# Two-layer transformer stack: layer normalisation moved from GpSimd to VectorE, a re-ordered first unit, the last sum in halves

## The chip, the cores and the metric

The kernel runs on one core of one Trainium2 chip. The metric is the device time of one execution in microseconds (us), as the median over several runs. The core has five engines with queues of their own, synchronised by semaphores: TensorE (PE), VectorE (DVE), ScalarE (ACT), GpSimd (POOL) and SyncE (SP), the last of which only issues transfers here.

## What is computed

The input x is 8 x 512 x 128 (batch, sequence, width), float32. Two attention layers with 16 heads of width 8 follow each other, each with a feed-forward step after it:

```python
x = x + attn_a(layernorm(x), WQ, WK, WV, WO)        # causal softmax, scale 1/sqrt(8)
x = x + ffn(layernorm(x), W_r, W_k, W_v, mu_r, mu_k)
x = x + attn_b(layernorm(x), W_q, W_k, W_v, W_o)    # rotary q, k; causal softmax, scale 1/sqrt(128)
x = x + ffn(layernorm(x), W_r, W_k, W_v, mu_r, mu_k)

def ffn(x, ...):            # x_prev: x one position later, zero first
    xr = mu_r * x + (1 - mu_r) * x_prev
    xk = mu_k * x + (1 - mu_k) * x_prev
    return sigmoid(xr @ W_r.T) * (square(relu(xk @ W_k.T)) @ W_v.T)
```

layernorm subtracts the mean over the width and divides by sqrt(variance + 1e-5).

## The kernel before

A unit is one batch element in one layer: 16 units, 0 to 7 of the first layer, 8 to 15 of the second. All of x stays in SBUF (`x_sb`), a unit's sequence as four tiles of 128 rows. Each engine's program is written out by hand as a loop over bodies u = -3 to 17 (`body`, one per engine), each with four slots s = 0 to 3 of twelve steps i; in body u the engine works on several units at once, at different distances. Semaphores hold the engines together; there is no planner, and every engine runs its list strictly in this order.

The main work of slot s in body u: pass 1 of unit u and head group s (L346, one matmul for each head and query tile, 48 rows of split bfloat16 terms), the row maxima by VectorE (`row_max`, L683), then two slots later pass 2 (L362), which forms the scores again with the maxima subtracted, the exponentials by ScalarE (`exps`, L531), the causal mask on the diagonal blocks by GpSimd (`mask`, L858), and the product with V (`times_v`, L378). Pass 1 and pass 2 each have a ring of three PSUM banks. GpSimd splits the maxima of a group into three bfloat16 parts (`split_max`, L843 to L850), TensorE transposes them (round max_t, L417), ScalarE copies them (L575), and four transfers put them beside the terms (`put_max`, L298).

Between these, one shared PSUM bank serves the other products, in the order of the table ROUNDS (step, name, unit offset, index): each takes the bank when the one before is taken out (`bank_before`). xn_t (L399) transposes the normalised input of unit u+2; qproj, kproj (L406) and vproj (L411) project it; onat and attn_t bring attention's output into shape; oproj (L437) ends attention; fx_t (L443) transposes the normalised feed-forward input of unit u-2, fk (L450), fr (L458) and fv (L465) are its three products. ScalarE's `take` empties the bank for most of them.

A normalisation is spread over three engines. VectorE makes the statistics (`stats` L698, `mean_var` L706), GpSimd 1/sqrt(variance + eps) (`inv_std`, L867 and L869) and then (x - mean) * rstd, four tiles of 128 x 128 (`normalise`, L878); that happens in slot 0, steps 7 and 8, for the input of unit u+2 (xn[0]), and in slot 1, step 6, for the feed-forward input of unit u-2 (xn[1]). `add_attn` (L739) makes that input, x_mid, in slot 1, step 1.

q and k are turned into three bfloat16 terms each: ScalarE's `cast_part` (L606, L609) and GpSimd's `rest` (L908, L910) in turns, then `send_terms` (L276, to DRAM) and `fetch_terms` (L286, back in the layout of pass 1). Units 8 to 15 are rotated before that: VectorE multiplies by the cosine (`rotate_cos`, L751), GpSimd by the sine and adds (`rotate`, L895 and L899, slot 0, step 10 of the body before), and ScalarE's first casts, in slot 1, step 1, wait for it (`rope_done`). ScalarE's copy of xn_t comes behind them in its list, at step 2.

At the start, VectorE and GpSimd set constants (L659 to L666, L816 to L828), and TensorE, ScalarE, VectorE and SyncE's later part wait for all ten `setup` counts; VectorE waits also for the whole first batch element (`x_in[0]`, L667). At the end `use_gate` (L759) forms the gated product, GpSimd adds x_mid (`add_ffn`, L918), and one transfer (L322) writes each batch element out.

## Time and profile before

| | us |
|---|---|
| median of three runs | 781.04 |
| lowest and highest | 780.31, 785.73 |
| the profiled execution | 781.0 |
| its span, first to last instruction | 779.3 |
| mean granted TensorE clock in it | 0.919 of full speed |

The span is what the profile's times refer to (0 is its start); the rest of the execution's time lies around it. Busy times say how long an engine had an instruction in work; for TensorE they are modelled, so that a busy TensorE may also be waiting inside. A wait in brackets behind an instruction is the idle time of its engine just before it and what ended it.

### The profile page before, as it was taken

How to read it: one execution, taken by the hardware profiler on the slowest of the kernel's cores; microseconds unless marked ns; L12 is line 12 of the kernel's file. 1: busy time of each engine (PE TensorE's matmuls, PEld its weight loads, DVE VectorE, ACT ScalarE, POOL GpSimd, SP SyncE). 2: the span in 40 equal slices, each digit the busy share in tenths (PEclk: the TensorE clock that was granted, in tenths of full speed). 3: DMA queues.
4: the chain of work that ended last, by engine and by line, in shares of the span. 5: the costliest groups of instructions: out<-in, count | busy, mean ns of one | idle time of the engine just before them, and what ended most of it. 6: DMA issues, size and time to landing. Idle time of an engine off the chain costs nothing.

```text
span 779.3 us, 16852 instructions
## 1 busy us (share of the span) xinstructions
PE 665.1 (85%) x5440; PEld 300.7 (39%) x5440; DVE 530.1 (68%) x2427; ACT 498.3 (64%) x1073; POOL 499.1 (64%) x829
## 2 busy tenths in 40 slices
PE   2489898989898998979797997979799798989855
PEld 0123343434343444434343443434344343434333
DVE  3187785968678695959587694867769486777220
ACT  1247876877777786767576675767677586666710
POOL 7254757485857667685948768495786848554522
PEclk9999998999899999999798897979999797999975
DMA  6422313113131313223132322303232221310200
GB/s 199 141 77 70 124 43 112 55 51 116 41 106 44 123 44 124 70 94 80 43 103 70 124 70 94 77 25 124 69 124 71 94 76 46 104 42 24 83 13 13
DMA packets 52375, 62.36 MB, mean 80 GB/s; under 512 B 5056, under 2 KB 38720, under 8 KB 52160
## 3 DMA queue, kind: packets, MB, share of 16 engines
q1 hardware_dynamic: 52288, 61.30, 26.9%
q8 instruction: 43, 0.70, 0.4%
q14 instruction: 44, 0.36, 0.2%
HBM read 29.03 MB, written 27.26 MB: 72 GB/s over the span
## 4 chain that ended last, share of the span: by engine, by line
PE 52%; DVE 16%; POOL 15%; issue 6%; SPq 4%; ACT 4%; DMA 4%; POOLq 0%; ACTq 0%; DVEq 0%
PE pv L378 12%; PE p L346 10%; DVE spill L683 9%; POOL xn L878 7%; PE shared L450 7%; PE p L362 5%; PE shared L406 4%; PE shared L458 4%; SPq L298 3%; DMA aug<-nmax_t 3%; POOL rstd L869 2%; PE shared L411 2%; PE shared L443 2%; PE shared L465 2%; DVE bn L698 2%
## 5 line engine op out<-in xcount | busy, mean ns | idle before, releaser
L683 DVE CUSTOM_DVE_ANT_0 spill<-p,causal 128x128 bf16<-128x128 f32 (+3 forms) x1024 | 443.0, 485 | 183.2 <-PE p L346 180.7
L531 ACT ACTIVATE probs<-p 128x512 f32<-128x512 f32 (+2 forms) x768 | 364.3, 525 | 81.1 <-PE p L362 76.2
L346 PE MATMUL p<-aug 48*128 48x128 bf16 (+3 forms) x1024 | 242.3, 323 | 16.5 <-DMA aug<-terms 8.7
L362 PE MATMUL p<-aug 51*128 51x512 bf16 (+3 forms) x1024 | 235.4, 319 | 7.3 <-DMA aug<-nmax_t 6.3
L858 POOL TENSOR_SCALAR_AFFINE_SELECT probs<-probs 128x512 f32<-128x512 f32 x256 | 161.2, 637 | 97.4 <-ACT probs L531 97.3
L378 PE MATMUL pv<-probs,v_aug 128*32 128x512 f32 (+3 forms) x2048 | 198.0, 460 | 0.0
L346 PEld LDWEIGHTS p<-aug 48*128 48x128 bf16 x1024 | 71.6, 97 | 206.6 <-DVE rmax L683 123.4
L683 DVE DVE_READ_ACCUMULATOR2_ANT rmax<- 128x1 f32 x1024 | 84.5, 83 | 0.0
L362 PEld LDWEIGHTS p<-aug 51*128 51x128 bf16 x1024 | 72.8, 97 | 25.7 <-DMA aug<-nmax_t 10.8
L378 PEld LDWEIGHTS pv<-probs,v_aug 128*32 128x32 f32 x2048 | 41.2, 110 | 56.7 <-issue 48.1
L450 PE MATMUL shared<-fx,w_mix 128*128 128x512 f32 x64 | 52.3, 965 | 3.9 <-ACT fx L584 3.0
L918 POOL TENSOR_TENSOR x_sb<-gated,x_mid 128x512 f32<-128x512 f32 x16 | 20.6, 1286 | 50.1 <-DVE gated L759 50.1
L878 POOL TENSOR_SCALAR xn<-x_sb,mv,rstd 128x128 f32<-128x128 f32 x64 | 50.6, 803 | 1.7
L878 POOL TENSOR_SCALAR xn<-x_mid,mv,rstd 128x128 f32<-128x128 f32 x64 | 50.0, 794 | 1.7
L417 PE MATMUL shared<-ident_b,nmax_p 128*12 128x128 bf16 x256 | 25.4, 223 | 27.2 <-ACT xn_t L548 24.9
L406 PE MATMUL shared<-xn_t,w_all 128*128 128x512 f32 x64 | 40.7, 721 | 5.6 <-ACT xn_t L548 3.0
L584 ACT COPY fx<-shared 128x512 f32<-128x512 f32 x16 | 9.4, 588 | 50.8 <-PE shared L443 50.8
L575 ACT COPY nmax_t<-shared 12x512 bf16<-12x512 bf16 x64 | 36.3, 568 | 8.6 <-PE shared L417 8.5
L443 PE MATMUL shared<-ident,xn 128*128 128x128 f32 x64 | 15.1, 379 | 28.4 <-POOL xn L878 28.4
L908 POOL TENSOR_TENSOR qk_rest<-qk_rot,parts 128x512 f32<-128x512 f32 x32 | 37.0, 1158 | 3.4 <-ACT parts L606 3.4
L417 PEld LDWEIGHTS shared<-ident_b,nmax_p 128*12 128x12 bf16 x256 | 15.8, 88 | 60.1 <-POOL nmax_p L849 32.4
L867 POOL TENSOR_TENSOR ve<-mv,eps_t 128x4 f32<-128x4 f32 x32 | 6.4, 199 | 49.9 <-DVE mv L706 49.9
(65 smaller groups left out, 694.5 us busy)
## 6 DMA issues: line engine op xcount, KB each, us to landing
aug<-terms SPq DMA_DIRECT2D x128, 192.0 KB, 3.5
terms<-parts SPq DMA_DIRECT2D x32, 384.0 KB, 3.1
terms<-parts SPq DMA_DIRECT2D x32, 256.0 KB, 3.2
terms<-parts SPq DMA_DIRECT2D x32, 128.0 KB, 3.1
aug<-nmax_t SPq DMA_DIRECT2D x256, 3.0 KB
qk_sw<-qk SPq DMA_DIRECT2D x16, 256.0 KB, 3.7
x_sb<-in_x SPq DMA_DIRECT2D x8, 256.0 KB, 5.8
out<-x_sb SPq DMA_DIRECT2D x8, 256.0 KB, 3.0
```

The source lines that it names most:

```text
L346: last = pe.matmul(out[:, n_, :], aug[row:row + TERM_ROWS, 0, pair, qt * P:(qt + 1) * P], aug[row:row + TERM_ROWS, 1, pair, 0:length], sta ...
L362: last = pe.matmul(p2[:, i % RING, m * width:(m + 1) * width], aug[row:row + AUG_ROWS, 1, pair, kt * P:(kt + 1) * P], aug[row:row + AUG_RO ...
L378: last = pe.matmul(pv[OW * j:OW * (j + 1), kt * P:SEQ], v_operand(v, kt, g, j), probs[g % 2][:, j, P_OFF[kt]:P_OFF[kt] + SEQ - kt * P], st ...
L406: last = pe.matmul(shared[:, :], weight(v, w), xn_t[v % 2][:, :], start=True, stop=True)
L417: last = pe.transpose(shared_b[0:4 * PARTS, tile_t(t)], nmax_p[:, t, :, :, :].rearrange("p a b k -> p (a b k)"), ident_b[:, :])
L450: last = pe.matmul(shared[:, :], w_mix[:, 1, old, :], fx[:, 1 - old:1 - old + SEQ], start=(old == 0), stop=(old == 1))
L531: act.activation(dst, src, ACT.Exp).then_inc(exp_done, 1)
L575: act.copy(nmax_t[:, :], shared_b[0:4 * PARTS, 0:SEQ]).then_inc(taken[name], 1)
L683: last = dve.tensor_tensor_reduce(out=spill[:, g % 2, GH * P * (qt * (qt + 1) // 2) + j * length:GH * P * (qt * (qt + 1) // 2) + (j + 1) * ...
L858: pool.affine_select(out=blk, in_=blk, compare_op=ALU.is_ge, fill=0.0, base=0, pattern=[[0, GH], [1, P]], channel_multiplier=-1).then_inc( ...
L878: pool.tensor_scalar(xn[which][:, t * P:(t + 1) * P], x[:, t * P:(t + 1) * P], mv[which][:, t, 0:1], rstd[which][:, t:t + 1], ALU.subtract ...
L908: pool.tensor_tensor(qk_rest[:, half], qk_rot[:, half], parts[:, 0, side, :], ALU.subtract).then_inc(rest0, 1)
```

## The change

Seven things change.

1. `normalise` runs on VectorE, at the same places of the order (slot 0, step 8; slot 1, step 6); GpSimd keeps `inv_std`. VectorE waits on `ln_rstd` for it.
2. `add_attn`, `stats` and `mean_var` of the feed-forward input move one step earlier in slot 1; `rotate_cos` of side 0 moves from step 5 to step 1 of slot 3.
3. In the order of the shared bank xn_t moves from step 3 to 2 of slot 1 and fr from step 3 to 1 of slot 2; ScalarE's second cast moves behind its copy of xn_t, and its taking of fr one step earlier.
4. First unit: x arrives as four tile loads with a semaphore each; the fills of `aug` and `v_aug` move behind the first mean and the first rstd (semaphore `operands_set`), and `setup` counts six steps; unit 0's `rest` runs on VectorE (`first_rest`).
5. `send_terms` waits for each side's parts on its own, in all units.
6. ScalarE makes one exponential of a single element ahead of everything.
7. Last unit: the sum of gated and x_mid runs on VectorE in two halves, each with an output transfer of its own.

```diff
 ROUNDS = [
     [(3, "vproj", 0, 0), (4, "max_t", -1, 3), (6, "attn_t", -2, 0), (10, "oproj", -2, 0)],
-    [(3, "xn_t", 2, 0), (4, "max_t", 0, 0), (9, "fx_t", -2, 0), (11, "fk", -2, 0)],
-    [(3, "fr", -2, 0), (4, "max_t", 0, 1), (8, "fv", -2, 0), (11, "qproj", 2, 0)],
+    [(2, "xn_t", 2, 0), (4, "max_t", 0, 0), (9, "fx_t", -2, 0), (11, "fk", -2, 0)],
+    [(1, "fr", -2, 0), (4, "max_t", 0, 1), (8, "fv", -2, 0), (11, "qproj", 2, 0)],
...
-        SETUP = 10
+        SETUP = 6
...
-            load_x(0, x_in[0])
+            for t in range(TILES):
+                sp.dma_start(x_sb[:, t * DM:(t + 1) * DM], xr[0][:, t, :]).then_inc(x_tile[t], 16)
...
-                sp.wait_ge(part0, due(sp, (v + 1) * 2))
-                sp.wait_ge(part1, due(sp, (v + 1) * 2))
-                sp.wait_ge(part2, due(sp, (v + 1) * 2))
...
-                for side, t0, n, part, step in TERM_RUNS:
+                for at, (side, t0, n, part, step) in enumerate(TERM_RUNS):
+                    if at % PARTS == 0:
+                        sp.wait_ge(part0, v * 2 + side + 1)
+                        sp.wait_ge(part1, v * 2 + side + 1)
+                        sp.wait_ge(part2, v * 2 + side + 1)
...
+            b = BATCH - 1
+            for n in range(2):
+                sp.wait_ge(x_half, n + 1)
+                at = b * SEQ + n * (SEQ // 2)
+                sp.dma_start(orr[b][:, 2 * n:2 * n + 2, :],
+                             x_sb[:, at:at + SEQ // 2].rearrange("p (t d) -> p t d", d=DM)).then_inc(out_done, 16)
...
+            act.wait_ge(warm_set, 1)
+            act.activation(warm[:, 1:2], warm[:, 0:1], ACT.Exp)
             act.wait_ge(setup, SETUP)
...
                             if i == 1:
                                 cast_part(u + 1, 0, 0)
-                                cast_part(u + 1, 0, 1)
                             if i == 2:
                                 take(u + 2, "xn_t", 0)
+                                cast_part(u + 1, 0, 1)
...
-                            if i == 2:
+                            if i == 1:
                                 take(u - 2, "fr", 0)
...
-            for par in range(2):
-
-                ones = slice(HALF * par + HALF // 2, HALF * (par + 1))
-                dve.memset(aug[ones, 1, :, :].rearrange("p a n -> p (a n)").bitcast(F32), TWO_MINUS_ONES).then_inc(setup, 1)
-            dve.wait_ge(x_in[0], 16)
...
                 last.then_inc(ln_mv[which], 1)
+                if v == 0 and which == 0:
+                    for par in range(2):
+
+                        ones = slice(HALF * par + HALF // 2, HALF * (par + 1))
+                        dve.memset(aug[ones, 1, :, :].rearrange("p a n -> p (a n)").bitcast(F32), TWO_MINUS_ONES).then_inc(operands_set, 1)
...
+            def normalise(v, which, x, t):
+
+                if not active(v):
+                    return
+                if t == 0:
+                    dve.wait_ge(ln_rstd[which], v + 1)
+                    dve.wait_ge(made["fx_t" if which else "xn_t"], v)
+                dve.tensor_scalar(xn[which][:, t * P:(t + 1) * P], x[:, t * P:(t + 1) * P], mv[which][:, t, 0:1],
+                                  rstd[which][:, t:t + 1], ALU.subtract, ALU.mult).then_inc(ln_done[which], 1)
...
+            def first_rest(v, k, side):
+
+                if v != 0:
+                    return
+                half = slice(side * SEQ, (side + 1) * SEQ)
+                dve.wait_ge((part0, part1)[k], due(dve, v * 2 + (side + 1)))
+                if k == 0:
+                    dve.tensor_tensor(qk_rest[:, half], qk_rot[:, half], parts[:, 0, side, :], ALU.subtract).then_inc(rest0, 1)
+                else:
+                    dve.tensor_tensor(parts[:, 2, side, :], qk_rest[:, half], parts[:, 1, side, :],
+                                       ALU.subtract).then_inc(part2, 1)
...
+                if v == UNITS - 1:
+                    dve.wait_ge(taken["fv"], UNITS)
+                    for n in range(2):
+                        half = slice(n * (SEQ // 2), (n + 1) * (SEQ // 2))
+                        dve.tensor_tensor(x_at(v + BATCH)[:, half], gated[:, half], x_mid[:, half], ALU.add).then_inc(x_half, 1)
...
+                            if i == 8:
+                                first_normalise(u + 2, 0)
...
                         if s == 1:
-                            if i == 1:
+                            if i == 0:
                                 add_attn(u - 2)
-                            if i == 2:
+                            if i == 1:
                                 stats(u - 2, 1, x_mid, 0)
...
-                            if i == 3:
+                            if i == 2:
                                 mean_var(u - 2, 1)
+                            if i == 6:
+                                normalise(u - 2, 1, x_mid, 0)
...
+                                first_rest(u + 1, 0, 0)
...
                         if s == 3:
+                            if i == 1:
+                                rotate_cos(u + 2, 0)
...
-                            if i == 5:
-                                rotate_cos(u + 2, 0)
...
-            pool.memset(v_aug[:, :, :, :, :, :], 0.0).then_inc(zeroed, 1)
-            pool.wait_ge(zeroed, 4)
-            for side in range(2):
-                pool.memset(v_aug[:, :, :, :, 2 * side, DH:HW], 1.0).then_inc(setup, 1)
+            pool.wait_ge(zeroed, 3)
...
                 pool.tensor_tensor(rstd[which][:, :], ve[which][:, :], mhalf[:, :], ALU.pow).then_inc(ln_rstd[which], 1)
+                if v == 0 and which == 0:
+                    pool.memset(v_aug[:, :, :, :, :, :], 0.0).then_inc(zeroed, 1)
+                    pool.wait_ge(zeroed, 4)
+                    for side in range(2):
+                        pool.memset(v_aug[:, :, :, :, 2 * side, DH:HW], 1.0).then_inc(operands_set, 1)
...
-                if not active(v):
+                if not active(v) or v == UNITS - 1:
                     return
                 pool.wait_ge(taken["fv"], due(pool, v + 1))
                 pool.tensor_tensor(x_at(v + BATCH), gated[:, :], x_mid[:, :], ALU.add).then_inc(x_ready, 1)
...
-                                normalise(u - 2, 1, x_mid, 0)
...
```

## Rows read from the trace of the kernel before

**Rows 1.** The profile's page, first part: busy time, share of the span, instructions.

```profile
PE 665.1 (85%) x5440; PEld 300.7 (39%) x5440; DVE 530.1 (68%) x2427; ACT 498.3 (64%) x1073; POOL 499.1 (64%) x829
```

**Rows 2.** The chain that ended last, by line, over the whole span.

```profile
by line: PE pv L378 12.5%; PE p L346 9.7%; DVE spill L683 8.7%; POOL xn L878 7.2%; PE shared L450 6.7%; issue 5.6%; PE p L362 5.3%; PE shared L406 4.3%; PE shared L458 3.8%; SPq L298 3.1%; DMA aug<-nmax_t 2.6%; POOL rstd L869 2.4%; PE share
```

**Rows 3.** The waits: who for whom, us in total, times, longest.

```profile
PE shared L443 <- POOL xn L878: 28.4, 16, 6.9
...
PE shared L417 <- ACT xn_t L548: 24.9, 8, 3.5
```

**Rows 4.** Windows by body: start:end, length, busy per engine, PEclk, DMA, GB/s.

```profile
109.60:152.10 42.50, 39.44 (x343) 18.39 (x341) 32.06 (x151) 30.76 (x68) 28.42 (x51) 0.92 0.26 77
...
320.70:364.80 44.10, 39.06 (x341) 17.65 (x341) 33.39 (x153) 31.08 (x68) 33.04 (x53) 0.96 0.30 86
...
638.80:684.10 45.30, 39.76 (x344) 18.42 (x339) 32.41 (x150) 30.11 (x66) 29.85 (x50) 0.89 0.32 92
```

**Rows 5.** The timeline of TensorE, slot 1 of three bodies: start, length.

```profile
252.78 0.66 PE L443 MATMUL shared<-ident,xn 128*128 128x128 f32 x4 [2.53 <-POOL xn L878]
...
341.43 1.96 PE L450 MATMUL shared<-fx,w_mix 128*128 128x512 f32 x4 [0.41 <-ACT fx L584]
...
764.14 3.75 PE L450 MATMUL shared<-fx,w_mix 128*128 128x512 f32 x4 [0.85 <-ACT fx L584]
```

**Rows 6.** Windows inside a full body (first) and a rotating one (others).

```profile
254.20:257.70 3.50, 3.42 (x6) 1.20 (x8) 0.91 (x4) 2.13 (x5) 3.50 (x5) 0.55 0.39 112
...
471.80:476.30 4.50, 3.88 (x33) 1.43 (x33) 2.83 (x10) 2.98 (x7) 4.32 (x7) 0.56 0.02 6
...
476.30:481.90 5.60, 5.51 (x14) 2.25 (x14) 1.31 (x4) 2.67 (x6) 5.60 (x7) 0.50 0.26 71
```

**Rows 7.** The lines: groups of equal instructions, busy us, mean ns.

```profile
L450 PE MATMUL shared<-fx,w_mix 128*128 128x512 f32 x64 | 52.3, 965 | 3.9 <-ACT fx L584 3.0
...
L878 POOL TENSOR_SCALAR xn<-x_mid,mv,rstd 128x128 f32<-128x128 f32 x64 | 50.0, 794 | 1.7
...
L807 DVE TENSOR_SCALAR w_mix<-w_ffn,mu 128x128 f32<-128x128 f32 x2 | 0.6, 286 | 0.0
...
L809 DVE TENSOR_SCALAR w_v<-w_ffn 128x128 f32<-128x128 f32 x1 | 0.2, 223 | 0.0
```

**Rows 8.** The timeline of a rotating body: GpSimd, ScalarE, TensorE.

```profile
460.85 3.21 POOL L878 TENSOR_SCALAR xn<-x_sb,mv,rstd 128x128 f32<-128x128 f32 x4
...
464.62 2.37 POOL L895 TENSOR_TENSOR qk_rest<-qk_sw,rope 128x1024 f32<-128x1024 f32 x1
...
467.13 2.36 POOL L899 TENSOR_TENSOR qk_rot<-qk_rot,qk_rest 128x1024 f32<-128x1024 f32 x1
...
461.55 1.75 ACT L531 ACTIVATE probs<-p 128x384 f32<-128x384 f32 x4
...
469.58 1.14 ACT L606 CAST parts<-qk_rot 128x512 bf16<-128x512 f32 x2 [3.92 <-POOL qk_rot L899]
...
471.83 0.38 PE L417 MATMUL shared<-ident_b,nmax_p 128*12 128x128 bf16 x4 [3.50 <-ACT xn_t L548]
```

**Rows 9.** The timeline of the first unit: VectorE, TensorE, ScalarE, SyncE.

```profile
3.70 1.76 DVE L666 MEMSET aug<- 32x2048 f32 x1 [0.48 <-DMA x_sb<-in_x]
...
6.10 0.87 DVE L698 BATCH_NORM_STATS2 bn<-x_sb 128x6 f32<-128x128 f32 x4 [0.63 <-POOL causal L827]
...
12.25 1.09 PE L399 MATMUL shared<-ident,xn 128*128 128x128 f32 x4 [12.25 <-POOL xn L878]
...
13.45 1.28 ACT L548 ACT_TABLE_LOAD   x1 [13.45 <-PE shared L399]
...
26.30 3.85 SPq L276 DMA_DIRECT2D terms<-parts  x6
```

**Rows 10.** One line, L751: durations, smallest, median, largest, in ns.

```profile
L751 DVE TENSOR_TENSOR qk_rot<-qk,rope x16: 686/687/852, 314.2 to 644.5; 128x512 f32<-128x512 f32 x16
```

**Rows 11.** The timeline of GpSimd at the end.

```profile
775.30 1.26 POOL L918 TENSOR_TENSOR x_sb<-gated,x_mid 128x512 f32<-128x512 f32 x1 [5.52 <-DVE gated L759]
```

More of the change, by code:

```diff
@@ L122, in build @@
         spill = sb("spill", [P, 2, GH * P_LEN], BF16)
+        warm = sb("warm", [P, 2])
         eps_t = sb("eps_t", [P, TILES])
@@ L165, in build @@
         x_in = [sem(f"x_in{i}") for i in range(3)]
+        x_tile = [sem(f"x_tile{t}") for t in range(TILES)]
+        operands_set, warm_set = sem("operands_set"), sem("warm_set")
         w_all_in, const_in, rope_in = sem("w_all_in"), sem("const_in"), sem("rope_in")
@@ L282, in fetch_terms @@
                 sp.wait_ge(terms_out, due(sp, (v + 1) * (16 * len(TERM_RUNS))))
+                if v == 0 and g == 0:
+                    sp.wait_ge(operands_set, 4)
                 sp.wait_ge(p2_full, due(sp, (v - 1) * (P2_UNITS * GROUPS) + P2_UNITS * (g + 1)))
@@ L319, in _ @@
             orr = out_d.rearrange("b (t p) d -> b p t d", p=P)
-            for b in range(BATCH):
+            for b in range(BATCH - 1):
                 sp.wait_ge(x_ready, 2 * BATCH + b + 1)
                 sp.dma_start(orr[b], x_sb[:, b * SEQ:(b + 1) * SEQ].rearrange("p (t d) -> p t d", d=DM)).then_inc(out_done, 16)
-            sp.wait_ge(out_done, 16 * BATCH)
+            b = BATCH - 1
[4 more added lines that the diff above has]
+                             x_sb[:, at:at + SEQ // 2].rearrange("p (t d) -> p t d", d=DM)).then_inc(out_done, 16)
+            sp.wait_ge(out_done, 16 * (BATCH + 1))
         @block.tensor
@@ L335, in pass1 @@
                     return
+                if u == 0 and g == 0 and i == 0:
+                    pe.wait_ge(operands_set, 4)
                 if i == 0:
@@ L563, in take @@
                 elif name == "vproj":
+                    if v == 0:
+                        act.wait_ge(operands_set, 4)
                     act.wait_ge(pv_full, due(act, (v - 1) * GROUPS))
@@ L658, in _ @@
         def _(dve):
+            dve.memset(warm[:, 0:1], 0.0).then_inc(warm_set, 1)
             dve.memset(fx[:, 0:1], 0.0).then_inc(setup, 1)
@@ L711, in first_stats @@
                     return
+                if v == 0:
+                    dve.wait_ge(x_tile[t], 16)
                 if t == 0:
-                    if isinstance(v, int) and v < 3:
+                    if 0 < v < 3:
                         dve.wait_ge(x_in[v], 16 if v < 2 else 16 * (BATCH - 2))
@@ L772, in body @@
                                 rotate_cos(u + 1, 1)
+                            if i == 8:
+                                first_normalise(u + 2, 0)
+                                first_normalise(u + 2, 1)
+                                first_normalise(u + 2, 2)
+                                first_normalise(u + 2, 3)
                         if s == 1:
+                            if i == 0:
+                                add_attn(u - 2)
                             if i == 1:
-                                add_attn(u - 2)
-                            if i == 2:
                                 stats(u - 2, 1, x_mid, 0)
@@ L780, in body @@
                                 stats(u - 2, 1, x_mid, 3)
-                            if i == 3:
+                            if i == 2:
                                 mean_var(u - 2, 1)
+                            if i == 6:
+                                normalise(u - 2, 1, x_mid, 0)
+                                normalise(u - 2, 1, x_mid, 1)
+                                normalise(u - 2, 1, x_mid, 2)
+                                normalise(u - 2, 1, x_mid, 3)
+                                first_rest(u + 1, 0, 0)
+                            if i == 8:
+                                first_rest(u + 1, 0, 1)
+                            if i == 10:
+                                first_rest(u + 1, 1, 0)
                         if s == 2:
+                            if i == 0:
+                                first_rest(u + 1, 1, 1)
                             if i == 8:
@@ L869, in inv_std @@
                 pool.tensor_tensor(rstd[which][:, :], ve[which][:, :], mhalf[:, :], ALU.pow).then_inc(ln_rstd[which], 1)
-            def normalise(v, which, x, t):
-                if not active(v):
-                    return
-                if t == 0:
-                    pool.wait_ge(ln_rstd[which], due(pool, v + 1))
-                    pool.wait_ge(made["xn_t" if which == 0 else "fx_t"], due(pool, v))
-                pool.tensor_scalar(xn[which][:, t * P:(t + 1) * P], x[:, t * P:(t + 1) * P], mv[which][:, t, 0:1],
-                                   rstd[which][:, t:t + 1], ALU.subtract, ALU.mult).then_inc(ln_done[which], 1)
-            def first_normalise(v, t):
-                if active(v):
-                    normalise(v, 0, x_at(v), t)
+                if v == 0 and which == 0:
[3 more added lines that the diff above has]
+                        pool.memset(v_aug[:, :, :, :, 2 * side, DH:HW], 1.0).then_inc(operands_set, 1)
             def rotate(v, step):
@@ L901, in rest @@
             def rest(v, k, side):
-                if not active(v):
+                if not active(v) or v == 0:
                     return
@@ L913, in add_ffn @@
             def add_ffn(v):
-                if not active(v):
+                if not active(v) or v == UNITS - 1:
                     return
```

13 lines of the change are left out of this document (4 added, 9 removed).

## The prediction

> **What bounds the kernel now.** I read the page's first part, the chain that ended last, the waits, and then single stretches. By the page TensorE is busy for 85% of the span, VectorE for 68%, GpSimd for 64% [rows 1]: a kernel near TensorE's end, in which an edit of GpSimd's work should pay little. The chain says otherwise: GpSimd's normalising line L878 holds 7.2% of it and the inverse deviation L869 another 2.4% [rows 2], though GpSimd idles a third of the time. The reader should see there a latency, not a load: TensorE stands until GpSimd has finished. The waits name two such places [rows 3]. TensorE idles 28.4 us, 16 times and at most 6.9, before the transposes L443 of the normalised feed-forward input, and 24.9 us, 8 times and at most 3.5, before the transposes L417 of the row maxima, until ScalarE has copied xn_t.
>
> The windows by body [rows 4] split the 16 units in two. Five bodies without rotation last 320.7 - 109.6 = 211.1 us together, 42.2 each; the eight that also rotate the next unit's q and k last 684.1 - 320.7 = 363.4, 45.4 each. VectorE is busy for only 32.1, 33.4 and 32.4 us in the three shown: it has room on average, if not at every place.
>
> The first place in close view [rows 5]: TensorE idles 2.53 us, then L443 starts at 252.78. The fk product L450 follows, and in its window (254.2 to 257.7) the granted clock is 0.55, near the lower of the two levels, 1.2 GHz, after that idle stretch [rows 6]. In a body where the clock held, the four L450 matmuls took 1.96 us [rows 5]. All sixteen groups took 52.3 us [rows 7] where 16 x 1.96 = 31.4 would do: 20.9 us go to a low clock after a wait.
>
> The second place, in a rotating body [rows 8]: GpSimd normalises the next unit's input for 3.21 us from 460.85, then, behind a mask, rotates in two steps from 464.62 to 467.13 + 2.36 = 469.5; ScalarE waits 3.92 us for that before its casts (469.58, two in 1.14 us), and only behind them copies xn_t, for which TensorE's L417 has waited 3.50 us at 471.83. Here too the clock falls behind the wait: 0.50 in the window from 476.3 [rows 6].
>
> **The change part by part.** The profiled execution took 781.0 us with a span of 779.3, so 1.7 lie outside; the median of the three runs is 781.04, the same. All terms are taken off 781.0.
>
> *What a normalisation costs on VectorE.* Before shows no tensor_scalar there with two per-partition scalars. The nearest row is L807 with one, same 128x128 float32 shape: 286 ns, and 223 ns with a constant, L809 [rows 7]. Four bn_stats of the same width finish in 0.87 us back to back [rows 9], so four normalisations take about 0.88 us, 0.2 a tile, where GpSimd takes 4 x 0.794 = 3.2 [rows 7]. From below 0.15, four in 0.6, if the second scalar is free and the pace is L809's; from above GpSimd's own 0.8 a tile. I take 0.2, the row of the same engine, operation and shape.
>
> *Feed-forward normalisation (slot 1, step 6).* POOL still makes rstd, now fed one step earlier; VectorE normalises 2.3 us faster (3.2 less 0.9). Add_attn, stats and mean_var each move up one step, which offsets the delay that the other normalisation puts in front of them. In the full bodies the wait of 2.53 ends, and the smaller ones of the rotating bodies too. In the last unit no other work stands beside it: of the longest wait, 6.9 us, only the 2.3 goes. So 28.4 - 6.9 + 2.3 = **23.8 us**; from below half of it, if rstd is still awaited.
>
> *Clock.* Of the 20.9 us at L450, 1.8 belong to the last unit, where TensorE idles in turns and L450 takes 3.75 us [rows 5]. Of the other 19.1 I take **17 us**, since some pauses remain (0.41 us before L450 even in the good case [rows 5]); bounds 8 and 19. What else slows between (0.56 in the window from 471.8 [rows 6]) I leave in the next term.
>
> *Rotating bodies.* Without its 3.21 us GpSimd could rotate 3.2 earlier, but the mask before the rotation waits for the exponentials: the first of four that start at 461.55 [rows 8] must end, about 462.0 (a quarter of 1.75 us on), then the mask takes about 0.6 (464.62 less 460.85 + 3.21). Rotation at 462.7 rather than 464.6: 1.9 us. The second of the two casts, half of 1.14, now comes behind the xn_t copy: 0.5 more. So 2.4 or 2.5 of 3.5 us, eight times: **19.5 us**. What is late next is the same chain, about 1 us of it, and GpSimd's split of the maxima close behind. In the window from 471.8 to 476.3, between L417 and L443, TensorE is busy for 3.88 of 4.5 us at a clock of 0.56 [rows 6]: I add 0.5 us a body, **4 us** (0 to 8).
>
> *VectorE's new load.* Sixteen units x 8 tiles x 0.2 = 25.6 us. In the full bodies that makes 32.1 + 1.6 = 33.7 us in a body of some 39, in the rotating ones 35 in 41: below TensorE. But at step 8 of slot 0 row maxima run back to back and TensorE follows them through a ring of three banks, so a part lands on the path; in slot 1 it lies in TensorE's transposes. I charge **5 us** (0 to 25.6). The waits that VectorE gains are on ln_rstd; behind them stand the row maxima of step 7 on, for which TensorE waits in turn. Moving fr two steps up and xn_t one changes order, not work; fr then starts behind k_relu, about where the TensorE queue gets there anyway: nothing, 0 to 0.5 us a body either way.
>
> *First unit.* The statistics now wait for four tile loads and six small set-up steps, not for all set-up: they ran at 6.10, behind GpSimd's causal mask [rows 9]. Four issues of about 0.5 us put the last load at 2.8; landing by 5 (estimate: the whole 256 KB, issued from 0.8 on, had landed before 6.10; with the same 5.3 us it would be 8.1). Then mean and variance to 5.4. But the two memsets of aug, 0.48 + 1.76 us each [rows 9], now sit between, to 9.9, so rstd is hidden and normalisation ends near 10.8: L399 starts 1.4 us before its 12.25. The table load, 1.28 us between L399 and the copy [rows 9], moves to the start. The rests go from GpSimd to VectorE, where a product of the same size, L751, takes 0.69 [rows 10], and the q side is sent without the k side: of six issues in 3.85 us [rows 9] two fall ahead of the old start, 1.3 us. 1.4 + 1.3 + 1.3 = **4.0 us** (0 to 5.5). Everything behind has set-up done long before; the loads of later batches only start earlier. Bodies 0 and 1 lose GpSimd's 3.2 us before their casts and rests: **2 us** (0 to 4).
>
> *Last sum.* GpSimd's add takes 1.26 us [rows 11]; VectorE's two halves about 0.4 each, the first half's transfer issued during the second. The end of the second issue is what counts: **0.4 us**, 0 to 0.8.
>
> Sum: 23.8 + 17 + 19.5 + 4 + 4 + 2 + 0.4 - 5 = 65.7; 781.0 - 65.7 = **715.3 us**.
>
> A rule that speaks against this. In the trace L751, with both operands in SBUF, takes 0.69 us mostly and 0.85 at most [rows 10], the longer ones beside GpSimd's normalisation: a hindrance of 0.16 us, not a wait for the other's whole instruction. The Trainium skill (SBUF — State Buffer, "Who interferes with whom") says that VectorE and GpSimd share a pair of ports, that tensor_scalar in a two-port mode takes it, and that the second to issue fully blocks. By that rule the time would be that of the fourth case below; the 0.85 does not bear full blocking out, and L807's 286 ns against L809's 223 reads as the slower mode, outside the rule, though no GpSimd work ran beside either.
>
> **The rivals.** *VectorE on the path, clock still low.* All 25.6 us of normalising land in row maxima that pace TensorE, and half of the clock term stays away: +20.6 + 8.5 = 744.4. For it: row maxima are back to back in slots 3 and 0. Against: 33 of 42 us busy.
> *More than forecast.* The rotation chain gives all of its 24.9 (+5.4), the clock all (+2), VectorE's cost is hidden (+5), bodies 0 and 1 give 4 (+2): 701.
> *Nothing moves.* rstd, still on GpSimd behind masks and maxima, comes so late that VectorE merely waits where TensorE did: only first unit and end, 4.4 us, remain, 777. Against: GpSimd loses 128 x 0.79 = 101 of its 499 us.
> *Slower.* Each normalisation on VectorE waits out a GpSimd instruction. After the change those average (499.1 - 101) / (829 - 128) = 0.57 us; 128 x 0.57 = 73 us on VectorE's row-maxima path, 788. It decides from 65.7 / 128 = 0.51 us of waiting a tile on. For it: rotations of 2.36 us stand beside slot 0's step 8. Against: the 0.16 us above.
>
> **How the numbers follow.** Forecast 0.62 (own range 703 to 730), VectorE on the path 0.22, more 0.10, nothing 0.02, slower 0.04. The range 698 to 745 takes in the first three but for their tails. About 1%, 8 us, is what a measurement here can tell from no change; the first three cases lie far beyond: faster 0.94, same 0.02, slower 0.04.
>
> **What would show it.** Right: normalisations of about 0.28 us on VectorE; TensorE's wait before L443 gone but for the last units; L417's wait under 1.5 us; L450 near 1.96; bodies near 39 and 41 us; the transposes L399 of the first unit near 10.8, its first pass-1 matmul 4 us earlier than before. Wrong: L450 still at 3.75 with no wait before it, VectorE waiting on rstd, or normalisations that stretch beside GpSimd.

## The result and the profile after

The changed kernel takes 789.49 us as the median of six runs (785.9 to 791.99), the kernel before beside it 781.84 (780.14 to 785.73): ratio 1.0087, 95% interval 1.0055 to 1.0119. I forecast 715.3 with a range of 698 to 745: the kernel is slower by 0.9% where I expected it to be faster by 8%. The profiled execution took 788.71 us, its span is 786.6 (before 779.3), its mean granted clock 0.916 (before 0.919). Line numbers below are those of the changed kernel: its normalisation is L763, the row maxima L698, pass 1 L361, the transposes of the feed-forward input L458 (L443 before), the first product behind them L465 (L450 before), the transposes of the maxima L432 (L417 before).

The page's first part, which answers to [rows 1]:

```profile
PE 664.7 (85%) x5440; PEld 300.2 (38%) x5440; DVE 617.3 (78%) x2562; ACT 499.2 (63%) x1074; POOL 400.9 (51%) x696
```

GpSimd has lost 98 us, as planned. VectorE has gained 87, where 128 normalisations at my 0.2 us would be 25.6. The groups of instructions by line say which:

```profile
L763 DVE TENSOR_SCALAR xn<-x_sb,mv,rstd 128x128 f32<-128x128 f32 x64 | 51.1, 864 | 1.5 <-POOL rstd L937 1.5
...
L763 DVE TENSOR_SCALAR xn<-x_mid,mv,rstd 128x128 f32<-128x128 f32 x64 | 39.6, 679 | 3.1 <-POOL rstd L937 3.0
...
L465 PE MATMUL shared<-fx,w_mix 128*128 128x512 f32 x64 | 50.9, 941 | 2.0 <-ACT fx L603 1.5
```

The second number behind the bar is the mean of one: 864 and 679 ns, of the order of the 794 that GpSimd took itself [rows 7]. A mean hides the spread, so the next view is this line's durations, smallest, median and largest:

```profile
L763 DVE TENSOR_SCALAR xn<-x_sb,mv,rstd x64: 327/466/2375, 9.3 to 621.0; 128x128 f32<-128x128 f32 x64
L763 DVE TENSOR_SCALAR xn<-x_mid,mv,rstd x64: 331/661/1209, 121.2 to 772.0; 128x128 f32<-128x128 f32 x64
```

The same instruction on the same shape takes from 327 to 2375 ns. The longest is as long as a rotation step on GpSimd. The timeline of a full body (slot 1, first) and of a rotating body (slot 0 and what follows) shows why. A full body is one without rotation.

```profile
251.14 1.16 POOL L966 TENSOR_TENSOR qk_rest<-qk_rot,parts 128x512 f32<-128x512 f32 x1
251.75 2.92 DVE L763 TENSOR_SCALAR xn<-x_mid,mv,rstd 128x128 f32<-128x128 f32 x4
252.25 0.64 POOL L926 TENSOR_SCALAR_AFFINE_SELECT probs<-probs 128x512 f32<-128x512 f32 x1
252.85 1.15 POOL L966 TENSOR_TENSOR qk_rest<-qk_rot,parts 128x512 f32<-128x512 f32 x1
...
254.73 0.91 PE L458 MATMUL shared<-ident,xn 128*128 128x128 f32 x4 [2.10 <-DVE xn L763]
...
256.48 2.91 PE L465 MATMUL shared<-fx,w_mix 128*128 128x512 f32 x4
...
472.21 1.75 ACT L548 ACTIVATE probs<-p 128x384 f32<-128x384 f32 x4
...
473.58 2.34 POOL L953 TENSOR_TENSOR qk_rest<-qk_sw,rope 128x1024 f32<-128x1024 f32 x1
473.63 5.50 DVE L763 TENSOR_SCALAR xn<-x_sb,mv,rstd 128x128 f32<-128x128 f32 x4
476.06 2.40 POOL L957 TENSOR_TENSOR qk_rot<-qk_rot,qk_rest 128x1024 f32<-128x1024 f32 x1
...
479.88 0.37 PE L361 MATMUL p<-aug 48*128 48x128 bf16 x2 [5.43 <-DVE rmax L698]
```

Four normalisations take 1.11 us where GpSimd is idle (so from 39.67) and 5.50 from 473.63, begun 0.05 us behind the first rotation step and ended at 479.13, behind the second (476.06 + 2.40 = 478.46). The row maxima stand behind them in VectorE's order, and TensorE idles 5.43 us for a maximum. In the full body the four take 2.92 us, the transposes wait as before, and L465 behind them has 2.91 us where 1.96 would do at the full clock [rows 5].

Taken one by one in the trace, 79 of the 128 normalisations begin while a GpSimd instruction runs, take 466 ns or more, and end 0.08 to 0.09 us behind the end of that instruction. Another 47 take 327 to 350 ns, and two in the first unit, beside the fills of `v_aug`, take 496 and 691. Here is one of the longest, alone in its stretch, with the rotation step that it met:

```profile
329.78 2.34 POOL L953 TENSOR_TENSOR qk_rest<-qk_sw,rope 128x1024 f32<-128x1024 f32 x1
329.83 2.38 DVE L763 TENSOR_SCALAR xn<-x_sb,mv,rstd 128x128 f32<-128x128 f32 x1
```

The rotation step ends at 332.12, the normalisation at 332.21.

TensorE's waits, against [rows 3]; the last line is the wait for the maxima in the kernel before:

```profile
PE p L361 <- DVE rmax L698: 47.9, 23, 5.4
PE shared L458 <- DVE xn L763: 26.1, 15, 4.8
...
PE shared L432 <- ACT xn_t L565: 0.3, 1, 0.3
```

```profile
PE p L346 <- DVE rmax L683: 5.4, 19, 0.8
```

The wait for ScalarE's copy is gone (24.9 us before), the one before the feed-forward's transposes is nearly what it was (28.4), and 47.9 us for the maxima are new (5.4 in the kernel before). The windows by body, against [rows 4], begin with the first full body, the first rotating one and the last rotating one. By their edges the five full bodies last 323.8 - 107.2 = 216.6 us, 43.3 each (42.2 before), and the seven rotating ones from there to 658.2 last 334.4, 47.8 each (45.4 before). The last, with four normalisations only, is 1.3 us shorter than before. What lies behind it lasts 786.6 - 702.2 = 84.4 us in place of 779.3 - 684.1 = 95.2; only two of the twelve normalisations there stand still, and the granted clock of that stretch is 0.90 in place of 0.84:

```profile
107.20:150.00 42.80, 39.10 (x342) 18.02 (x340) 35.89 (x159) 31.02 (x68) 22.40 (x43) 0.96 0.25 76
...
323.80:371.90 48.10, 41.03 (x342) 18.54 (x340) 41.01 (x163) 30.94 (x68) 27.56 (x45) 0.89 0.28 79
...
658.20:702.20 44.00, 38.89 (x334) 18.06 (x332) 34.87 (x148) 29.64 (x65) 25.94 (x43) 0.88 0.32 92
```

### The profile page after: what moved, and what is told of

It is laid out like the page before. It is cut to its first block, busy times and chain, and to the rows that moved or that the text cites. A ratio compares the mean times of both kernels' runs of the same rounds, so it can differ in the third digit from the quotient of the medians.

```text
span 786.6 us, 16875 instructions
## 1 busy us (share of the span) xinstructions
PE 664.7 (85%) x5440; PEld 300.2 (38%) x5440; DVE 617.3 (78%) x2562; ACT 499.2 (63%) x1074; POOL 400.9 (51%) x696
## 4 chain that ended last, share of the span: by engine, by line
PE 61%; DVE 22%; issue 6%; ACT 4%; SPq 3%; DMA 2%; POOL 1%; ACTq 0%; DVEq 0%; POOLq 0%
PE pv L393 16%; PE p L361 12%; DVE xn L763 11%; DVE spill L698 8%; PE shared L465 6%; PE p L377 6%; PE shared L421 5%; PE shared L473 4%; SPq L305 3%; PE shared L426 2%; PE shared L441 2%; DMA aug<-nmax_t 2%; PE shared L480 2%; PE shared L432 2%; PE shared L414 1%
## 5 line engine op out<-in xcount | busy, mean ns | idle before, releaser
L698 DVE CUSTOM_DVE_ANT_0 spill<-p,causal 128x128 bf16<-128x128 f32 (+3 forms) x1024 | 440.0, 485 | 116.8 <-PE p L361 101.3
L361 PE MATMUL p<-aug 48*128 48x128 bf16 (+3 forms) x1024 | 240.6, 319 | 60.9 <-DVE rmax L698 47.9
L926 POOL TENSOR_SCALAR_AFFINE_SELECT probs<-probs 128x512 f32<-128x512 f32 x256 | 163.9, 645 | 126.8 <-ACT probs L548 126.7
L393 PE MATMUL pv<-probs,v_aug 128*32 128x512 f32 (+3 forms) x2048 | 200.2, 464 | 0.0
L361 PEld LDWEIGHTS p<-aug 48*128 48x128 bf16 x1024 | 71.2, 96 | 244.8 <-DVE rmax L698 122.6
L698 DVE DVE_READ_ACCUMULATOR2_ANT rmax<- 128x1 f32 x1024 | 84.0, 82 | 0.0
L465 PE MATMUL shared<-fx,w_mix 128*128 128x512 f32 x64 | 50.9, 941 | 2.0 <-ACT fx L603 1.5
L763 DVE TENSOR_SCALAR xn<-x_sb,mv,rstd 128x128 f32<-128x128 f32 x64 | 51.1, 864 | 1.5 <-POOL rstd L937 1.5
L968 POOL TENSOR_TENSOR parts<-qk_rest,parts 128x512 bf16<-128x512 f32 x30 | 34.6, 1155 | 32.2 <-ACT parts L628 30.6
L900 POOL CAST nmax_p<-rmax 128x16 bf16<-128x16 f32 x64 | 13.6, 212 | 64.8 <-DVE rmax L698 64.8
L763 DVE TENSOR_SCALAR xn<-x_mid,mv,rstd 128x128 f32<-128x128 f32 x64 | 39.6, 679 | 3.1 <-POOL rstd L937 3.0
L473 PEld LDWEIGHTS shared<-w_mix,fx 128*128 128x128 f32 x256 | 29.8, 191 | 17.2 <-ACT k_relu L607 17.2
L458 PE MATMUL shared<-ident,xn 128*128 128x128 f32 x64 | 13.0, 338 | 26.1 <-DVE xn L763 26.1
```

Source lines behind the costliest of these rows:

```text
L361: last = pe.matmul(out[:, n_, :], aug[row:row + TERM_ROWS, 0, pair, qt * P:(qt + 1) * P], aug[row:row + TERM_ROWS, 1, pair, 0:length], sta ...
L393: last = pe.matmul(pv[OW * j:OW * (j + 1), kt * P:SEQ], v_operand(v, kt, g, j), probs[g % 2][:, j, P_OFF[kt]:P_OFF[kt] + SEQ - kt * P], st ...
L465: last = pe.matmul(shared[:, :], w_mix[:, 1, old, :], fx[:, 1 - old:1 - old + SEQ], start=(old == 0), stop=(old == 1))
L473: last = pe.matmul(shared[:, tile_t(t)], fx[:, at:at + P], w_mix[:, 0, old, :], start=(old == 0), stop=(old == 1))
L698: last = dve.tensor_tensor_reduce(out=spill[:, g % 2, GH * P * (qt * (qt + 1) // 2) + j * length:GH * P * (qt * (qt + 1) // 2) + (j + 1) * ...
L763: dve.tensor_scalar(xn[which][:, t * P:(t + 1) * P], x[:, t * P:(t + 1) * P], mv[which][:, t, 0:1], rstd[which][:, t:t + 1], ALU.subtract, ...
```

## The experiments

Theory behind the first four: a normalisation on VectorE and an instruction on GpSimd exclude each other, and the one that comes second stands still until the other ends. Rivals: the operation is just slow there, another part of the change costs the time, or a form with other operands is free of it.

**GpSimd stands aside** (in `inv_std`, all units but the first):

```diff
                 pool.tensor_tensor(rstd[which][:, :], ve[which][:, :], mhalf[:, :], ALU.pow).then_inc(ln_rstd[which], 1)
+                if v:
+                    pool.wait_ge(ln_done[which], (v + 1) * TILES)
```

> Edit: as the changed kernel, but GpSimd, behind each rstd, waits until VectorE has normalised, so that no GpSimd instruction runs beside a normalisation. Theory (exclusive access: a normalisation on VectorE stands still until the GpSimd instruction that runs beside it has ended): four normalisations take 1.1 us everywhere, as they do in the first unit where GpSimd is idle, instead of up to 5.5; TensorE's wait of 5.4 us at the start of slot 1 in the rotating bodies falls below 2; rotating bodies go from 48 to about 44 us, the full ones from 43.3 to about 41: 735 to 755 us. Rival one (plain load: the four instructions are slow by themselves, or VectorE is simply too full): 2 to 5 us for four remain, time 785 or more. Rival two (the re-ordered bank and casts cost the time): four take 1.1 us but the time stays at 780 or more.

Measured: 747.9 us, ratio 0.955 (0.9502 to 0.9597). GpSimd has more waiting to do and nothing else has changed, yet the kernel gains 41.6 us on the changed one. The lines:

```profile
L763 DVE TENSOR_SCALAR xn<-x_mid,mv,rstd 128x128 f32<-128x128 f32 x64 | 19.6, 370 | 3.1 <-POOL rstd L937 3.0
L763 DVE TENSOR_SCALAR xn<-x_sb,mv,rstd 128x128 f32<-128x128 f32 x64 | 17.9, 348 | 1.5 <-POOL rstd L937 1.5
```

```profile
PE p L361 <- DVE rmax L698: 14.7, 23, 1.3
```

90.7 us of VectorE have become 37.5, and TensorE's wait for maxima has gone from 47.9 to 14.7. The operation is not slow; it stood still.

**Another form, two operands in SBUF:**

```diff
-                dve.tensor_scalar(xn..., x..., mv[which][:, t, 0:1], rstd[which][:, t:t + 1], ALU.subtract, ALU.mult)
+                dve.scalar_tensor_tensor(out=xn..., in0=x..., scalar=mv[which][:, t, 0:1],
+                                         in1=rstd[which][:, t:t + 1].broadcast_to([P, P]),
+                                         op0=ALU.subtract, op1=ALU.mult)
```

> Edit: as the changed kernel, but the normalisation is a scalar_tensor_tensor with rstd broadcast as a second operand in SBUF instead of a tensor_scalar with two per-partition scalars; the same arithmetic. Theory in its narrow form (only the tensor_scalar form takes the exclusive access; L751 with two operands showed 0.85 against 0.69 us beside GpSimd): about 0.3 us each, at most 0.5 beside GpSimd, four in 1.2 to 1.6; 730 to 755 us. In its wide form (every VectorE instruction with a second stream from SBUF waits out GpSimd): four still take up to 5 us in the rotating bodies, 780 to 795. Rival (plain load or order): no less than 780 with short normalisations.

Measured: 795.24 us, ratio 1.0172 (1.0116 to 1.0228).

```profile
L763 DVE SCALAR_TENSOR_TENSOR xn<-x_sb,mv,rstd 128x128 f32<-128x128 f32 x64 | 53.5, 894 | 1.5 <-POOL rstd L938 1.5
L763 DVE SCALAR_TENSOR_TENSOR xn<-x_mid,mv,rstd 128x128 f32<-128x128 f32 x64 | 39.7, 678 | 3.0 <-POOL rstd L938 3.0
```

It stands still as long: this other operation, which reads two tensors from SBUF, is no way out.

**The change without the move** (normalisation back on GpSimd, everything else kept; the fill of `v_aug` behind the first of them):

> Edit: as the changed kernel, but the eight normalisations of a unit are back on GpSimd, at the places of the kernel before; all other edits stay. Theory (the move alone costs the time): the other edits gain, 2 to 3 us in the first unit and little elsewhere, 772 to 780. Rival two (re-ordering costs): 786 or more.

Measured: 773.32 us, ratio 0.9873 (0.9815 to 0.993). The other edits gain about 8 us.

**The move without the rest of the change** (the kernel before, `normalise` on VectorE at the same steps as after):

> Edit: the kernel before with nothing but the eight normalisations of a unit moved to VectorE, at the same steps; order, first unit and last sum as before. Theory (exclusive access): normalisations of up to 2.4 us beside the rotation, rotating bodies about 48 us, 785 to 800. Rival two (re-ordering costs): the move alone shows the forecast gain, 720 to 760.

Measured: 811.87 us, ratio 1.0375 (1.0324 to 1.0426): the move alone costs 30 us. Its lines have 855 and 805 ns. 30 - 8 is 22, and the whole change costs 8: the parts do not add up. One difference is in the lines: in the whole change, where `mean_var` comes a step earlier, the feed-forward normalisation takes 679 ns, not 805. What that is worth in time was not tried.

**GpSimd stands aside in slot 0 only** (`if v and which == 0`):

> GpSimd stands aside for the first normalisation of a unit (slot 0) alone; the second (slot 1) runs beside GpSimd's rests and masks again. Theory (a normalisation costs the path what it stands still, each place by itself): the rotating bodies keep most of their gain (5.50 us for four back to 1.11), the full bodies lose theirs (their four in slot 1 take 2.9 us again), and the time is 760 to 772 us, between the 748 us with the wait in both places and the 789 us with none. Rival (slot 0 alone is what matters, slot 1's stall is hidden): 750 us or less. Second rival (slot 1 alone matters): 780 us or more.

Measured: 773.68 us, ratio 0.9916 (0.9887 to 0.9945), 16 us below the changed kernel and 26 above the run with both waits; the 772 at the end of the expected range was just passed. The waits tell the two places apart:

```profile
PE shared L458 <- DVE xn L763: 26.8, 15, 4.8
...
PE p L361 <- DVE rmax L698: 14.7, 23, 1.3
```

Slot 0 made the new wait for maxima (47.9 to 14.7). Slot 1 holds the wait before the feed-forward's transposes (26.8, still all there; 8.3 with both waits) and with it the clock: L465 has 52.5 us here, 43.5 with both.

**A form with a running sum.** Each normalisation also writes the sum of what it computes to a column nobody reads. In this form the second operation belongs to the sum alone, so this kernel's normalised values lack the factor rstd.

```diff
-                                  rstd[which][:, t:t + 1], ALU.subtract, ALU.mult)
+                                  rstd[which][:, t:t + 1], ALU.subtract, ALU.mult, accum_out=ln_sum[:, t:t + 1])
```

> The changed kernel with one thing different: each normalisation also sums its output into a column that nobody reads (the accumulating form of tensor_scalar); GpSimd has no added wait. Theory (only a form of the instruction that takes the port VectorE shares with GpSimd stands still, and the accumulating form does not take it): a normalisation takes 0.3 to 0.5 us beside GpSimd's masks, rests and rotations, none over 1 us, the maxima of slot 1 are no longer late by 5.4 us, and the time is 735 to 752 us. Rival (any normalisation on VectorE stands still beside GpSimd, whatever its form): means of 0.68 and 0.86 us as in the changed kernel, and a time of 785 to 800 us.

Measured: 722.01 us, ratio 0.9257 (0.9206 to 0.9307), 13 us below the expected range, with no wait added to GpSimd. The fences show the page's first part, the durations of the line, the group of the first feed-forward product (L466 here), the wait for ScalarE's copy (L433 here), and windows of three bodies (full, rotating, rotating):

```profile
PE 638.6 (89%) x5440; PEld 291.3 (41%) x5440; DVE 569.2 (79%) x2690; ACT 498.6 (69%) x1074; POOL 399.5 (56%) x696
```

```profile
L764 DVE TENSOR_SCALAR_CACHE_REDUCE xn<-x_sb,mv,rstd x64: 399/401/404, 9.3 to 558.6; 128x128 f32<-128x128 f32 x64
...
L764 DVE TENSOR_SCALAR_CACHE_REDUCE xn<-x_mid,mv,rstd x64: 395/402/407, 121.2 to 703.3; 128x128 f32<-128x128 f32 x64
```

```profile
L466 PE MATMUL shared<-fx,w_mix 128*128 128x512 f32 x64 | 34.6, 666 | 1.9 <-ACT fx L604 1.5
```

```profile
PE shared L433 <- ACT xn_t L566: 2.0, 6, 0.4
```

```profile
186.60:226.30 39.70, 37.67 (x342) 17.56 (x340) 34.16 (x165) 30.98 (x68) 22.26 (x43) 1.00 0.27 82
...
468.90:509.10 40.20, 38.12 (x342) 17.64 (x340) 35.33 (x170) 30.78 (x68) 27.45 (x45) 1.00 0.34 94
...
386.10:428.60 42.50, 40.38 (x342) 18.20 (x340) 35.66 (x171) 31.28 (x68) 27.74 (x46) 0.92 0.32 89
```

395 to 407 ns, beside rotations, rests and masks alike: nothing stands still, though a single instruction is slower than the 327 of the other form alone. The windows give the price of the clock as well: two rotating bodies of one kernel, VectorE busy for 35.3 and 35.7 us, differ by 2.3 us, with a granted clock of 1.00 and 0.92.

**Twice the instructions in that form**, subtraction and multiplication apart (nothing left out):

```diff
+                dve.tensor_scalar(xn..., x..., mv[which][:, t, 0:1], 0.0, ALU.subtract, ALU.add, accum_out=...)
...
+                dve.tensor_scalar(xn..., xn..., rstd[which][:, k:k + 1], 0.0, ALU.mult, ALU.add, accum_out=...)
```

> Each normalisation in two summing instructions, the subtraction and then the multiplication, so that VectorE does the whole of it in the form that does not stand still, with twice the instructions of the run with one summing form (722 us, whose output lacks the factor of the reciprocal deviation): 256 in place of 128, some 0.48 us each, 61 us of VectorE's time more than in that run. Theory (VectorE's own time is mostly covered, standing still was what cost): a quarter to a half of the added time reaches the end, 737 to 752 us. Rival (VectorE's time is on the path in full, so that moving the work there costs what it takes whatever its form): 722 + 61 = 783 us, 775 or more. Second rival (fully covered): 728 us or less.

Measured: 772.75 us, ratio 0.9888 (0.9849 to 0.9927): 51 us more than with one. Both the theory (752 at most) and its rivals missed. An instruction with one per-partition scalar took 343 ns rather than 401, so only 94.5 - 54.6 = 40 us were added to this line, and VectorE's busy time rose by 32; the kernel lost more than VectorE did. So VectorE's own time is not mostly covered here, as that theory had it. The page's first part and a wait:

```profile
PE 664.6 (87%) x5440; PEld 299.0 (39%) x5440; DVE 601.0 (78%) x2946; ACT 500.4 (65%) x1074; POOL 400.2 (52%) x696
```

```profile
PE p L363 <- DVE rmax L700: 32.0, 23, 2.6
```

TensorE does the same work in 664.6 us of busy time in place of 638.6. That is 26 us in which it has work but runs slower, at a mean clock of 0.929 in place of 0.972; the rest is in its waits for maxima (18.7 to 32.0) and for the feed-forward input (9.4 to 23.4).

**The first normalisation earlier, GpSimd standing aside:**

```diff
 VectorE, slot 0:  first_normalise(u + 2, 0..3) at i == 6, was i == 8
 GpSimd, slot 0:   inv_std(u + 2, 0) at i == 5, was i == 7
```

> GpSimd still stands aside during every normalisation after the first, as in the run with that wait, but the first normalisation's variance and its four instructions are issued earlier (GpSimd's half at step 5 of slot 0, VectorE's at step 6 in place of step 8), in a stretch in which GpSimd has nothing to do. Theory (what the wait gave back is held by GpSimd's late start): the 3.43 us for which GpSimd waited ahead of each mask and rotation go, the rotation starts about 2 us earlier, the rotating bodies shorten from 44.4 to some 43 us, and the time is about 738 us (730 to 744). Rival (the rotation is not late for anyone, the path of a rotating body runs through the maxima and TensorE): the wait goes and the time stays at 748 us (745 to 751). Second rival: the earlier normalisation delays a maximum on VectorE by 1.1 us in each body and the time is over 751 us.

Measured: 736.7 us, ratio 0.9461 (0.9405 to 0.9516), as the theory has it. GpSimd's longest wait for a normalisation fell from 3.4 to 1.8 us, TensorE's wait for maxima from 14.7 to 4.5.

**The second one earlier too:**

```diff
 VectorE, slot 1:  normalise(u - 2, 1, x_mid, 0..3) at i == 4, was i == 6
 GpSimd, slot 1:   inv_std(u - 2, 1) at i == 3, was i == 6
```

> The run with the first normalisation moved early (736.7 us), and the second one as well: its variance is made by GpSimd right behind the maxima of slot 1 (step 3, ahead of the mask, in place of step 6) and its four instructions run on VectorE at step 4 in place of step 6; GpSimd still stands aside during all eight. Theory (the feed-forward's transposes, L458, still wait for these four, 18.5 us over the run, and GpSimd's rests queue behind the wait): the transposes' wait falls below 8 us, and the time is about 729 us (724 to 734). Rival (the transposes then wait for ScalarE or for their own place in TensorE's order, and a maximum of slot 1 is late instead): 735 to 742 us.

Measured: 766.29 us, ratio 0.9824 (0.9774 to 0.9875), 30 us worse than the run before it, a miss of both. The wait that I aimed at did fall, from 8.3 to 4.8 us. The rival's mechanism came instead, a late maximum, at a far higher price. TensorE in slot 1 of a full body, first in this run, then in the run before:

```profile
210.20 0.39 PE L361 MATMUL p<-aug 48*128 48x512 bf16 x1 [1.22 <-DVE rmax L698]
...
211.36 0.66 PE L458 MATMUL shared<-ident,xn 128*128 128x128 f32 x4
...
212.86 3.29 PE L465 MATMUL shared<-fx,w_mix 128*128 128x512 f32 x4 [0.22 <-ACT fx L603]
```

```profile
204.69 0.65 PE L458 MATMUL shared<-ident,xn 128*128 128x128 f32 x4 [0.28 <-DVE xn L763]
...
206.19 1.96 PE L465 MATMUL shared<-fx,w_mix 128*128 128x512 f32 x4
```

A pause of 1.22 us in place of 0.28 stands 2.7 us ahead of L465, and the four matmuls take 3.29 us in place of 1.96; the granted clock is 0.50, the lower level of 1.2 GHz, from 213 to 215. Over the run TensorE's busy time is 660.6 us against 638.8, and L465 has 52.3 against 41.6. So some 22 of the 31.5 us by which the profiled span grew are clock; TensorE's idle time grew by the other 10.

**The first one earlier again**, the second left where it was:

```diff
 VectorE, slot 0:  mean_var(u + 2, 0) at i == 1, was 4;  first_normalise(u + 2, 0..3) at i == 4, was 6
 GpSimd, slot 0:   inv_std(u + 2, 0) ahead of split_max(u - 1, 3) at i == 2, was 5;  the wait for ln_done behind split_max
```

> The run with the first normalisation moved early (736.7 us), moved on once more: VectorE's mean and variance at step 1 of slot 0 (from 4), its four instructions at step 4 (from 6), GpSimd's share of it ahead of the maxima of slot 0 (step 2, from 5), and GpSimd stands aside behind those maxima. The second normalisation stays where it was. Theory (in a rotating body the masks and the rotation still start 2 us late behind the first normalisation, ScalarE's casts and copy of the transposed input end late with it, and TensorE pauses 2.2 us before the maxima's transposes, L432, after which it sometimes gets half the clock at the feed-forward's first product): the masks start 2 us earlier, the wait of L432 for the copy falls from 15.9 us to under 6, and the rotating bodies go from 41.4 and 44.1 us by turns to 40 to 41 us: 720 us (714 to 728). Rival (an earlier normalisation makes an early maximum of slot 0 late, as the second one did to a maximum of slot 1, and TensorE's clock falls there): 740 to 765 us.

Measured: 723.9 us (721.46 to 733.86), ratio 0.9265 (0.918 to 0.9349). This version leaves nothing out and beats both kernels. Its windows (full, rotating), one group, and two waits:

```profile
187.75:227.04 39.29, 37.52 (x342) 17.57 (x340) 33.65 (x161) 31.02 (x68) 22.24 (x42) 1.00 0.28 84
387.30:428.30 41.00, 38.05 (x343) 17.58 (x341) 34.90 (x163) 30.92 (x68) 27.43 (x44) 1.00 0.34 92
```

```profile
L465 PE MATMUL shared<-fx,w_mix 128*128 128x512 f32 x64 | 36.2, 692 | 4.0 <-ACT fx L603 3.8
```

```profile
PE shared L432 <- ACT xn_t L565: 11.7, 8, 1.7
...
PE p L361 <- DVE rmax L698: 3.8, 10, 1.0
```

The rotating bodies are 41.0 us as expected and keep the full clock; the wait for the copy fell less than I wrote (15.9 to 11.7, not under 6).

## Why the prediction was wrong

The failed step is the price of a normalisation on VectorE, "0.2 a tile", and with it the paragraph that set the exclusion aside on L751's 0.16 us of hindrance [rows 10]. Alone, four take 1.11 us, so 0.28 a tile, not far off; in the changed kernel the 128 took 90.7 us in place of 25.6, since most of them stood still until a GpSimd instruction ended. L751 was no fair row for it: it is another operation, and what it met was a GpSimd normalisation of 0.79 us, not a rotation step of 2.4. There it was read rightly: where it took 0.85 us, it began 0.13 us into one and ended 0.19 behind its end, while waiting that one out and then taking its own 0.69 would be 1.35 us. Why it came off so lightly is not tested.

The Trainium skill (SBUF — State Buffer, "Who interferes with whom") says that tensor_scalar can take the port pair shared with GpSimd, but not in the form that also writes its accumulator, and that two SBUF inputs contend with a GpSimd instruction that reads SBUF. The normalisations agree with it: 2375 ns at the longest, 894 as a mean with two operands, 407 at the longest with the sum. L751's 0.85 us is milder than the full wait.

By the steps, each against what I wrote:

- *Feed-forward wait, -23.8*: it fell by 2.3 (28.4 to 26.1), and 2.1 of that is the last unit's (6.9 to 4.8), where I had put 2.3; the other fifteen gave next to nothing of their 21.5. The normalisation, 0.9 in my sum, took 2.92 in the full body shown, little less than GpSimd's 3.2. With GpSimd standing aside the wait is 8.3, a gain of 20.1.
- *Clock, -17*: L465 has 50.9 us against 52.3, a gain of 1.4. It hung on the step before, as the text said, but not on that alone. With that wait at 8.3 us, L465 has 43.5 where GpSimd stands aside, 41.6 with the first normalisation early and 36.2 with it earlier again; the sum form, at a wait of 9.4, has 34.6. The last two are gains of 16.1 and 17.7. In the run with both early the wait is only 4.8, and L465 still has 52.3, behind late maxima.
- *Rotating bodies, -19.5*: the wait fell by 24.6 (24.9 to 0.3), and the rotation begins 473.58 - 472.21 = 1.37 us behind the exponentials in place of 464.62 - 461.55 = 3.07 [rows 8], 1.7 earlier where I wrote 1.9. So the mechanism came; its size this run does not show, since TensorE also comes late to that place, after waiting up to 5.4 us for a maximum. With the sum form, where no such wait is over 1.6 us, the wait for the copy is 2.0. VectorE gave the gain back: *new load, +5* measured +42.5 (TensorE's wait for maxima, 5.4 to 47.9), above even my upper bound of 25.6, which was the instructions' own time and left standing still out. The *4 us* of clock behind it did not come: the rotating body shown has 0.89.
- *First unit, -4.0*: the first pass-1 matmul starts at 32.83 in place of 36.74, so -3.9; the transposes start at 10.70 (10.8 forecast), as the timeline of the changed kernel's first unit has them:

```profile
9.29 1.26 DVE L763 TENSOR_SCALAR xn<-x_sb,mv,rstd 128x128 f32<-128x128 f32 x4
...
10.70 1.09 PE L414 MATMUL shared<-ident,xn 128*128 128x128 f32 x4 [10.70 <-DVE xn L763]
...
32.83 0.79 PE L361 MATMUL p<-aug 48*128 48x128 bf16 x6 [7.66 <-issue]
```

- *Bodies 0 and 1, -2*: they last 72.8 us together against 71.3, so +1.5.
- *Last sum, -0.4*: from the start of the gated product to the span's end 4.0 us against 4.8, so -0.8.

Together -2.3 - 1.4 - 24.6 + 42.5 - 3.9 + 1.5 - 0.8 = +11; the span grew by 7.3, and the other 3.7 are spread over terms that I did not follow.

The fourth rival, with a chance of 0.04, gave 788, and 789.49 was measured, but its arithmetic is not borne out in full: a normalisation stood still for (90.7 - 37.5) / 128 = 0.42 us on average, not 0.57 and not past its point of decision at 0.51. The mechanism was the right one, and the total came out alike in part by luck: the feed-forward and clock terms, which that sum granted to the change, failed as well.

What the runs bear out is the diagnosis of the kernel before: latency before two transposes, and a lower clock behind the waits (that the one causes the other is not shown, see the end). Once hardly any normalisation stands still, the bodies of the last run are 39.3 and 41.0 us (I wrote "near 39 and 41"), and the time is 722 with the sum form or 723.9 in that run, 7 and 9 us above the value forecast and inside its range.

## What to carry to other kernels

Before moving work from GpSimd to VectorE, list what GpSimd will be doing at that moment, and take the longest of it as the price from above for each moved instruction (here 2.4 us, where the mean loss came to 0.42) unless a row shows that form running undisturbed beside GpSimd; a price from a quiet stretch is one from below. Three cures worked here: a wait added to the other engine, an earlier place, and a form of the instruction that does not collide. And read TensorE's busy time as work divided by clock: two runs with the same matmuls and 26 us between their busy times differ in the granted clock (0.972 and 0.929), not in work.

## What the runs showed that I had not expected

One instruction of VectorE varied from 327 to 2375 ns by what GpSimd did, while the form with a sum, slower by itself (401 and 82 ns for reading the sum), stayed between 395 and 407. With one per-partition scalar in place of two it was 58 ns shorter (343).

Bodies come in two lengths with the granted clock: 41.4 and 44.2 us in the two shown of the run with the first normalisation early, at 1.00 and 0.92:

```profile
393.20:437.40 44.20, 40.62 (x343) 18.50 (x341) 35.36 (x163) 30.88 (x68) 27.81 (x45) 0.92 0.30 86
437.40:478.80 41.40, 37.62 (x342) 17.47 (x340) 35.10 (x163) 30.91 (x68) 27.68 (x45) 1.00 0.32 91
```

Both bodies issue the same instructions. Why the clock fell in the one and held in the other is left open: pauses of 2.25 and 2.22 us stood ahead of L432 in them, and neither was tried by itself. Where I followed the lower clock in a timeline it came behind a pause of TensorE, but no run changed a pause and nothing else: that the pause is the cause is argued, not shown.
